# Group norm and attention over 32 images: the first image's statistics and evictions by channel tile, the value fold split around the first scores, the second image's statistics moved

### What does this kernel compute?

```python
h = group_norm(x, norm_w, norm_b)              # 8 groups of 32 channels, over 32x32 pixels
qkv = jnp.einsum('oc,bchw->bohw', qkv_w, h)
q, k, v = jnp.split(qkv, 3, axis=1)            # C = 256, N = 1024
attn = jnp.einsum('bnc,bcm->bnm', q, k) * C ** (-0.5)
attn = jax.nn.softmax(attn, axis=-1)
out = jnp.einsum('bnm,bmc->bnc', attn, v)
return x + jnp.einsum('oc,bchw->bohw', proj_w, out) + proj_b[None, :, None, None]
```

### What was edited?

- Image 0's statistics are made for each channel tile by itself: after `bn_aggr`, a TensorE product with a block-diagonal averaging matrix gives the group's moments on every channel, with eps added through `eps_column`; GpSimd takes the root for one tile at a time. Gain and shift are one multiply-add, done by ScalarE for the high part and by VectorE or ScalarE into `h_first` (the `probs` buffer) for the low part.
- `mixw` is folded, evicted and used one row tile at a time. The two first `mix` tasks are evicted as 128 columns (HEAD) and then the rest, and scores(0) waits for the heads.
- `valw` is folded into another PSUM bank: one half ahead of scores(0), the other behind it; its eviction follows the first exp and the first maximum.
- Image 1's statistics run in steps 0 and 1 behind the maxima, its group statistics in step 1 (they were in step 0), its scaling in step 3 (was 2), its high parts in steps 3 and 4 (were 2 and 3). GpSimd's low part of image 1 is one operation for a tile (was two). VectorE has two small operations more for each later image, and its low part is a plain subtract.
- 16 warm-up products, and 10 more behind the first group product (were 28).

```diff
-WARM = 28
+WARM = 16
+REWARM = 10
+HEAD = 128
         def norm_step(b):
-            return MEAN_STEP if b else 0
+            return MEAN_STEP if b else MEAN_STEP - 1
...
+            first_high(0, 0, first_hi_ready)
+            rest_scale(0)
+            first_high(1, 0, h_hi_ready)
+            for k in range(CT):
+                act.wait_ge(mixw_done, k + 1)
+                nc.scalar.mul(mixw_hi[:, k], ps_mixw[:, k], SCALE).then_inc(mixw_hi_ready, 1)
+            first_high(0, 1, first_hi_ready)
+            rest_scale(1)
+            first_high(1, 1, h_hi_ready)
             for task in PROLOGUE:
-                task_high(task)
-            act.wait_ge(valw_done, 1)
-            nc.scalar.copy(valw_hi[:], ps_fold[:, 1]).then_inc(fold_hi, 1)
+                head_high(task)
+            for task in PROLOGUE:
+                rest_high(task)
...
+                if g == 0:
+                    act.wait_ge(valw_done, 1)
+                    nc.scalar.copy(valw_hi[:], ps_valw).then_inc(valw_hi_ready, 1)
...
                 pool.wait_ge(h_hi_ready, CT * c + t + 1)
-                nc.gpsimd.tensor_tensor(here, here, bias, ALU.add).then_inc(biased, 1)
-                pool.wait_ge(biased, CT * POOL_NORMS.index(c) + t + 1)
-                nc.gpsimd.tensor_tensor(h_lo[:, c % 2, t, cols], here, h_hi[:, c % 2, t, cols].bitcast(F32),
+                nc.gpsimd.tensor_tensor(h_lo[:, c % 2, t], x_of(c)[:, t], h_hi[:, c % 2, t].bitcast(F32),
                                         ALU.subtract).then_inc(h_ready, 1)
...
+            first_half_stats(0, 0)
+            first_half_stats(0, 1)
+            first_moments(0)
+            first_variance(0)
+            first_half_stats(1, 0)
+            first_scale(0)
+            first_half_stats(1, 1)
+            first_moments(1)
+            first_norm(0)
+            first_variance(1)
+            first_low(0)
+            mixw_low(0)
+            first_scale(1)
+            first_norm(1)
+            mixw_low(1)
+            first_low(1)
             for t in range(CT):
-                channel_stats(0, t)
-            group_stats(0)
-            group_scale(0)
...
-            for t in range(CT):
-                channel_stats(1, t)
-            dve.wait_ge(fold_hi, 2)
-            nc.vector.tensor_tensor(valw_lo[:], ps_fold[:, 1], valw_hi[:].bitcast(F32),
-                                    ALU.subtract).then_inc(fold_lo, 1)
+                rest_low(t)
+            for task in PROLOGUE:
+                head_low(task)
+            for task in PROLOGUE:
+                rest_of_low(task)
...
                 if b + 1 < B:
-                    if b > 0 and 0 <= i - norm_step(b) + 2 < CT:
-                        channel_stats(b + 1, i - norm_step(b) + 2)
+                    for t in range(CT):
+                        if i == stats_step(b, t):
+                            channel_stats(b + 1, t)
                     if i == norm_step(b) + 2:
                         group_scale(b + 1)
                         for t in range(CT):
-                            centre(b + 1, t)
+                            scale(b + 1, t)
...
+                    if g == 0:
+                        pe.wait_ge(head_lo, k + 1)
+                    if g == 1:
+                        pe.wait_ge(task_lo, count[("mix", 0, k, 0)])
...
+            for t in range(CT):
+                nc.tensor.matmul(ps_stats[:, t, 0:3], averaging[:], eps_column[:], start=True, stop=False)
+            keep_warm(WARM)
+            group_first(0)
+            keep_warm(REWARM)
             pe.wait_ge(qk_loaded, DMA_INC)
-            fold(ps_fold[:, 0], 0, qkv_rows[:, CT:2 * CT]).then_inc(mixw_done, 1)
+            fold(ps_mixw, 0, 0, 0, qkv_rows[:, CT:2 * CT])
+            group_first(1)
+            fold(ps_mixw, 0, 1, 0, qkv_rows[:, CT:2 * CT]).then_inc(mixw_done, 1)
+            for t in range(CT):
+                last = fold(ps_mixw, 1, t, 0, qkv_rows[:, CT:2 * CT])
+            last.then_inc(mixw_done, 1)
+            first_mix()
             pe.wait_ge(v_loaded, DMA_INC)
             pe.wait_ge(proj_loaded, DMA_INC)
-            fold(ps_fold[:, 1], 2 * CT, projT).then_inc(valw_done, 1)
-            pe.wait_ge(fold_lo, 1)
-            first_mix()
+            for t in range(CT):
+                fold(ps_valw, 0, t, 2 * CT, projT)
...
                     scores(g)
+                if g == 0:
+                    for t in range(CT):
+                        last = fold(ps_valw, 1, t, 2 * CT, projT)
+                    last.then_inc(valw_done, 1)
```

More of the change, by code:

```diff
@@ L93, in attention_block @@
         valw_lo = sb("valw_lo", [P, CT, C], F32R)
-        warm = sb("warm", [P, P])
+        averaging = sb("averaging", [P, P])
+        eps_column = sb("eps_column", [P, 3])
+        first_stats = sb("first_stats", [P, CT, 3])
+        first_var = sb("first_var", [P, CT])
+        first_rstd = sb("first_rstd", [P, CT])
+        first_gain = sb("first_gain", [P, CT])
+        first_shift = sb("first_shift", [P, CT])
         x_sb = sb("x_sb", [P, CT, N])
@@ L121, in attention_block @@
         gain = sb("gain", [P, CT])
+        mu_gain = sb("mu_gain", [P, CT])
+        shift = sb("shift", [P, CT])
         neg_max = sb("neg_max", [P, 2])
@@ L150, in attention_block @@
         valw_done = sem("valw_done")
-        fold_hi = sem("fold_hi")
-        fold_lo = sem("fold_lo")
+        valw_hi_ready = sem("valw_hi_ready")
+        valw_lo_ready = sem("valw_lo_ready")
+        blank_ready = sem("blank_ready")
+        averaging_ready = sem("averaging_ready")
+        mixw_hi_ready = sem("mixw_hi_ready")
+        mixw_lo_ready = sem("mixw_lo_ready")
+        first_aggregated = sem("first_aggregated")
+        first_stats_ready = sem("first_stats_ready")
+        first_grouped = sem("first_grouped")
+        first_var_ready = sem("first_var_ready")
+        first_rstd_ready = sem("first_rstd_ready")
+        first_gain_ready = sem("first_gain_ready")
+        first_shift_ready = sem("first_shift_ready")
+        first_scaled = sem("first_scaled")
+        rest_scaled = sem("rest_scaled")
+        head_hi = sem("head_hi")
+        head_lo = sem("head_lo")
         bn_ready = sem("bn_ready")
@@ L349, in norm_high, with first_high, rest_scale, head_high @@
             def norm_high(c, t):
-                act.wait_ge(centred, CT * c + t + 1)
-                nc.scalar.activation(h_hi[:, c % 2, t], x_of(c)[:, t], ACT.Identity,
-                                     bias=gain_b[:, t:t + 1]).then_inc(h_hi_ready, 1)
+                act.wait_ge(normed, CT * (c - 1) + t + 1)
+                nc.scalar.copy(h_hi[:, c % 2, t], x_of(c)[:, t]).then_inc(h_hi_ready, 1)
+            def first_high(half, t, ready):
+                cols = slice(half * BANK, (half + 1) * BANK)
+                act.wait_ge(first_shift_ready, t + 1)
+                nc.scalar.activation(h_hi[:, 0, t, cols], x_sb[:, t, cols], ACT.Identity,
+                                     bias=first_shift[:, t:t + 1], scale=first_gain[:, t:t + 1]).then_inc(ready, 1)
+            def rest_scale(t):
+                cols = slice(BANK, N)
+                act.wait_ge(first_shift_ready, t + 1)
+                nc.scalar.activation(h_first[:, t, cols], x_sb[:, t, cols], ACT.Identity,
+                                     bias=first_shift[:, t:t + 1], scale=first_gain[:, t:t + 1]
+                                     ).then_inc(rest_scaled, 1)
+            def head_high(task):
+                act.wait_ge(task_done, count[task])
+                nc.scalar.copy(task_target(task, mix_hi, val_hi)[:, 0:HEAD], bank_of(task)[:, 0:HEAD]
+                               ).then_inc(head_hi, 1)
+            def rest_high(task):
+                act.wait_ge(head_lo, count[task])
+                nc.scalar.copy(task_target(task, mix_hi, val_hi)[:, HEAD:], bank_of(task)[:, HEAD:]
+                               ).then_inc(task_hi, 1)
             def split_high(g):
@@ L409, in _, with norm_low, first_root @@
         def _(pool):
-            def norm_low(c, t, cols=slice(0, N)):
-                here = x_of(c)[:, t, cols]
-                bias = gain_b[:, t:t + 1].broadcast_to(list(here.shape))
+            def norm_low(c, t):
                 pool.wait_ge(h_hi_ready, CT * c + t + 1)
-                nc.gpsimd.tensor_tensor(here, here, bias, ALU.add).then_inc(biased, 1)
-                pool.wait_ge(biased, CT * POOL_NORMS.index(c) + t + 1)
-                nc.gpsimd.tensor_tensor(h_lo[:, c % 2, t, cols], here, h_hi[:, c % 2, t, cols].bitcast(F32),
+                nc.gpsimd.tensor_tensor(h_lo[:, c % 2, t], x_of(c)[:, t], h_hi[:, c % 2, t].bitcast(F32),
                                         ALU.subtract).then_inc(h_ready, 1)
+            def first_root(t):
+                pool.wait_ge(first_var_ready, t + 1)
+                nc.gpsimd.tensor_tensor(first_rstd[:, t:t + 1], first_var[:, t:t + 1], minus_half[:], ALU.pow
+                                        ).then_inc(first_rstd_ready, 1)
```

(116 more changed lines are left out.)

43 lines of the change are left out of this document (25 added, 18 removed).

### What does the profiler show before the change?

How to read it: one execution, slowest core, us unless ns; L and a number is a source line. 1 busy time by engine, 2 the same in 40 slices (tenths; PEclk the granted TensorE clock), 3 DMA queues, 4 the chain that set the end, 5 groups by cost and what they waited for, 6 DMA issues and landing times.

```text
span 243.9 us, 3571 instructions; the slowest of 8 cores (242.4 to 243.9 us)
## 1 busy us (share of the span) xinstructions
PE 234.4 (96%) x1152; PEld 197.7 (81%) x1152; DVE 177.9 (73%) x252; ACT 131.6 (54%) x174; POOL 11.3 (5%) x13
## 2 busy tenths in 40 slices
PE   7888999988999999999999999999999999999995
PEld 7866888776888888888888888888888888888785
DVE  1579788899888875979788875979556955678331
ACT  2052568986757536585557536585565556654100
POOL 0000005800000000000000000000000000000000
PEclk9999999999999999999999999999999999999999
DMA  5930007577564319862675319352684368448741
GB/s 115 283 118 1 3 10 163 95 211 213 98 164 59 113 16 234 210 153 80 120 184 106 112 20 233 94 97 78 124 217 67 112 122 214 69 123 186 194 172 44
DMA packets 16929, 30.63 MB, mean 126 GB/s; under 512 B 1680, under 2 KB 3984, under 8 KB 16912
## 3 DMA queue, kind: packets, MB, share of 16 engines
q1 hardware_dynamic: 16768, 30.41, 51.7%
q10 hardware_dynamic: 144, 0.00, 0.0%
HBM read 9.44 MB, written 4.19 MB: 56 GB/s over the span
## 4 chain that ended last, share of the span: by engine, by line
PE 70%; DVE 9%; issue 8%; ACT 6%; DMA 4%; SPq 1%; DVEq 0%; POOL 0%; ACTq 0%; POOLq 0%
PE ps_out L599 10%; PE ps_out L600 10%; PE ps_out L601 10%; PE ps_scores L599 10%; PE ps_scores L601 9%; PE ps_scores L600 9%; PE ps_task L601 4%; PE ps_task L600 4%; PE ps_task L599 4%; DMA x_sb<-x 3%; DVE neg_max L490 2%; ACT probs L392 2%; DMA moved<-flipped 2%; DVE bn L441 1%; ACT pT_hi L361 1%
## 5 line engine op out<-in xcount | busy, mean ns | idle before, releaser
L392 ACT ACTIVATE probs<-ps_scores,neg_max 128x1024 f32<-128x1024 f32 x32 | 35.7, 1115 | 46.3 <-DVE neg_max L490 46.2
L490 DVE TENSOR_REDUCE neg_max<-ps_scores 128x1 f32<-128x1024 f32 x32 | 39.1, 1221 | 26.9 <-PE ps_scores L601 26.7
L599 PE MATMUL ps_scores<-h_hi,mix_hi 128*128 128x512 f32 x128 | 50.3, 393 | 2.4 <-DVE mix_lo L479 1.8
L399 ACT ACTIVATE probs<-probs,row_inv 128x1024 f32<-128x1024 f32 x32 | 36.9, 1154 | 28.0 <-DVE row_inv L495 27.8
L600 PE MATMUL ps_scores<-h_lo,mix_hi 128*128 128x512 f32 x128 | 49.9, 390 | 0.0
L601 PE MATMUL ps_scores<-h_hi,mix_lo 128*128 128x512 f32 x128 | 49.9, 390 | 0.0
L599 PE MATMUL ps_out<-pT_hi,val_hi 128*128 128x512 f32 (+1 forms) x112 | 43.0, 384 | 0.4 <-DVE pT_lo L485 0.4
L600 PE MATMUL ps_out<-pT_lo,val_hi 128*128 128x512 f32 (+1 forms) x112 | 42.9, 383 | 0.0
L601 PE MATMUL ps_out<-pT_hi,val_lo 128*128 128x512 f32 (+1 forms) x112 | 42.8, 382 | 0.0
L485 DVE TENSOR_TENSOR pT_lo<-moved,pT_hi 128x1024 fp32r<-128x1024 f32 x32 | 38.3, 1199 | 3.0 <-ACT pT_hi L361 3.0
L511 DVE STREAM_TRANSPOSE flipped<-probs 128x1024 f32<-128x1024 f32 x32 | 39.5, 1234 | 0.8 <-ACT probs L399 0.8
(11 more groups left out here) (63 smaller groups left out, 264.5 us busy)
## 6 DMA issues: line engine op xcount, KB each, us to landing
moved<-flipped SPq DMA_DIRECT2D x60, 256.0 KB, 4.7
y<-x SPq DMA_DIRECT2D x8, 512.0 KB, 7.3
out<-y SPq DMA_DIRECT2D x7, 512.0 KB, 5.4
x_sb<-x SPq DMA_DIRECT2D x2, 1024.0 KB, 7.0
x_sb<-x SPq DMA_DIRECT2D x4, 256.0 KB, 5.4
y<-x SPq DMA_DIRECT2D x1, 1024.0 KB, 10.8
moved<-flipped SPq DMA_DIRECT2D x8, 128.0 KB, 3.1
flipped<-qkv_w SPq DMA_DIRECT2D x1, 512.0 KB, 8.0
```

Source lines behind the costliest of these rows:

```text
L392: nc.scalar.activation(probs[:, s].rearrange("p (d j a) -> p d j a", d=QUARTERS, a=Q), by_quarter, ACT.Exp, bias=neg_max[:, s:s + 1], accu ...
L399: nc.scalar.mul(probs[:, s], probs[:, s], row_inv[:, s:s + 1]).then_inc(scaled, 1)
L490: nc.vector.tensor_reduce(neg_max[:, g % 2:g % 2 + 1], ps_scores[:, g % 2], AX_X, ALU.max, negate=True).then_inc(max_ready, 1)
L599: nc.tensor.matmul(dst, w_hi, m_hi, start=start, stop=False)
```

### What were the times without the change?

| what | before |
|---|---|
| time, median of 3 | 259.91 us (259.07 to 270.48) |
| profiled execution, span of the slowest core | 243.9 us |
| granted TensorE clock, all cores | 0.999 to 1.000 |
| busy, share of the span: TensorE, VectorE, ScalarE, GpSimd | 96%, 73%, 54%, 5% |
| TensorE busy, 10.00 to 16.00 us | 4.32 of 6.00 us |
| TensorE busy, 16.00 to 20.10 us | 3.01 of 4.10 us |
| TensorE busy, 20.10 to 31.00 us | 10.90 of 10.90 us |
| TensorE busy, 42.00 to 48.00, 48.00 to 54.00 us | 5.54, 5.31 of 6.00 us |
| TensorE busy, 54.00 to 62.00 us | 7.14 of 8.00 us |
| TensorE busy, 62.00 to 240.00 us | 177.60 of 178.00 us |
| last column piece of x that the statistics wait for lands | about 8.8 us |

### Faster or slower?

The kernel now needs 2.3% more time.

The kernel after took 265.58 us (median of 4, 265.3 to 267.37) against 259.75 us for the kernel before: 5.8 us slower, ratio 1.023, 95% interval 1.016 to 1.030: slower clear of the noise, with 2% inside the interval.

The account below looks back on a forecast made before the run. TensorE's queue was taken to bound the kernel, almost without a gap from 20.10 us. A 1.6 us later start less a 0.76 us wait gave about 0.8 us slower, 0.3 us likelier: 260.2 us, range 257.8 to 261.5.

Parts of the forecast that it names:

- the chain: Image 1's normalisation one step later: VectorE, ScalarE's copy, GpSimd ending near 51.0 us, TensorE going on near 51.1 us.
- 1.6 - 0.76 = 0.8 us: Whole kernel: 1.6 us later at TensorE's wait for GpSimd, less a 0.76 us wait that goes; about 0.8 us slower.
- 0.3 us: Whole kernel: the likelier slowdown, below the sum of about 0.8 us, as ScalarE may be a little earlier than reckoned.
- The late start of image 1's product: TensorE's wait for GpSimd at 49.48 us: over 3 us instead of 0.69, going on near 51.1 us, 1.6 us later.
- the forecast head start: Prologue: scores(0) start near 17.5 us instead of 20.10, 2.6 us won; 1.6 us after the fold, expected not to last.
- VectorE's row without a pause: VectorE busy without a pause from 25.5 us, image 1's statistics behind maxima 0 and 1; maximum 6 stays near 51.0 us.
- its copy of the second tile: ScalarE's copy for image 1's second tile moves from 43.41 to about 47.5 us.
- GpSimd's last operation: Image 1's low part: one operation of 2.4 us instead of two, ending near 51.0 us instead of 49.34.
- A wait reckoned at over 3 us: TensorE waits over 3 us for GpSimd's half, where it had waited 0.69 us at 49.48 us.
- The fold's second half: Second half of the value fold stands in TensorE's queue behind scores(0), giving back 1.0 us of the 2.6 us won.
- the 0.76 us wait ahead of the first scores of image 1: TensorE's wait at 55.95 us goes away, since its VectorE pieces are no later: 0.76 us won.
- The strongest way to the other side: If GpSimd's half is ready in time, 1.6 us are kept and waits of 0.69 and 0.76 us go: 256.8 us.

### Why was the prediction wrong?

It foresaw the chain and a small loss, and forecast 260.2 us (257.8 to 261.5), a change within 2%; measured were 265.58 us against 259.75 us.

**Main cause of the measured outcome.** Image 1's group statistics, scaling and high parts come one step later, so GpSimd finishes image 1's low parts at 53.93 instead of 49.34 us. TensorE waits 3.58 us for them (0.69 us before) and then loses 1.6 us at half clock. That single edit in the kernel before gives 251.3 against 245.2 us, 6.1 us slower; the whole change at full clock gives 251.8 against 245.5 us, 6.3 us slower. With the step, and image 1's statistics, put back in the kernel after, 3.5 of the 6.3 us come back.

**The sum by rows.** 4.60 us later at image 1's first product, + 1.6 us at half clock, - 0.76 us of a wait that goes = 5.4 us, and the first product with transposed scores does start 5.40 us later (65.90 against 60.50 us). Another 0.9 us comes in the loops behind it, where TensorE waits for nothing: from maximum 9 to maximum 31 the kernel after takes 148.50 us and the kernel before 147.62 us, on cores with the full clock there. Together 6.3 us, as measured at full clock; the first comparison, in which the 259.75 us of the kernel before point to lower clocks on both sides, had 5.8 us. The prediction had 1.6 - 0.76 = 0.8 us and then took 0.3 us. Three terms were at fault:

1. *The late start of image 1's product, put at 1.6 us, is 4.6 us.* Three parts:
   - Scores(0) start at 18.65 and not 17.5 us, 1.15 us of the forecast head start missing. In the new prologue the first tile's group product stands in TensorE's row behind 16 warm-up products: the moments are ready at 6.82 us, the product runs at 8.88 us. VectorE then takes the gain of tile 0 in front of the last statistics of tile 1, which begin at 10.76 us though they ended by 10.32 us before. No run took these apart. Maximum 1, which had waited 0.76 us for its scores, begins at 27.02 us, where VectorE's row without a pause was forecast from 25.5 us on, and maximum 6 runs at 52.75 and not 51.0 us.
   - ScalarE stood 0.88 us before the first transposed pair, and took it up at 43.96 us; the prediction named no wait there. With the part above, its copy of the second tile started at 49.41 and not 47.5 us.
   - GpSimd's last operation took 3.32 and not 2.4 us. In the kernel before it took 2.39 us, with none of VectorE's `pT_lo` pieces (low parts of the transposed scores) running when it began. This one was ready at 50.61 us while such a piece ran from 50.53 to 51.71 us. The extra 0.9 us is near the overlap of 1.1 us.
2. *The half clock was left out.* A wait reckoned at over 3 us was priced as idle time only. It costs 1.6 us more behind it; with ten spare products put into the wait, the four cores that escaped the clock of 0.81 were 1.7 us shorter.
3. *The later images were put at nothing.* The 0.9 us between maxima 9 and 31 (148.5 us) is in all four kernels with the rest of the change that were profiled at full clock there; with the later step alone they are 147.62 us apart, as before. Why TensorE is slower there is open.

**What held.** The fold's second half costs 1.0 us in TensorE's row; the 0.76 us wait ahead of the first scores of image 1 goes; VectorE hardly pauses from maximum 1 on (14.97 of 16.50 us busy from 27.00 to 43.50 us), though TensorE had no gap there either; GpSimd's wait is what TensorE meets in step 6. The head start is gone by the third maximum, as forecast: maxima 0, 1 and 2 begin at 21.87, 27.02 and 32.78 us, against 24.05, 28.56 and 32.26 us before. The way to the loss was right up to GpSimd; what follows the wait was missing from it, and the sizes were off. One reading was too generous: in the kernel before, the statistics of image 1 don't lie wholly in idle time, as maximum 0 begins at 24.05 us with VectorE busy right up to it, though its scores had ended at 23.07 us.

**The strongest way to the other side** (the head start is kept if GpSimd is in time, about 3 us faster) was tried: with the step and the statistics put back in the kernel after, the wait for GpSimd goes and the time is 248.0 against 245.2 us, still 1.0% slower. TensorE then waits 3.16 us one step on, for the low part of `mix`. TensorE's head start did not help here, as VectorE's row had not moved forward with it: on the same core its statistics of image 1 began at 20.28 us, against 19.90 us in the kernel before.

**The lower clock.** The spells at 0.81 in the profile after are not the loss: at full clock the difference is 6.3 us, against 5.8 us in the first comparison. Whether the change makes such spells likelier is open.

### What carries over to other kernels?

Before work is moved out of idle time ahead of a loop, follow the queue of every engine to the last step that consumes it: here a start 1.45 us earlier (0.7 us in the median of the cores) was paid for with one loop step more on a chain VectorE, ScalarE, GpSimd, TensorE, which was already 0.69 us late. Price a long wait of TensorE twice, as idle time and as the slower products behind it (0.43 against 0.23 us). Test such a change by its smallest part in the old kernel, and take that part out of the new one too: the one line alone cost 6.1 us, but with it (and the statistics' place) put back in the new kernel 2.8 of the 6.3 us stayed. Compare medians over the cores as well as the slowest core.

### What did the runs show of the hardware?

- A GpSimd operation with two SBUF inputs of 1024 columns is delayed by a VectorE operation with two SBUF inputs that began just ahead of it, and the other way round. GpSimd: 3.32 us with 1.1 us of overlap, 2.96 us with 0.7 us (the kernel after with ten spare TensorE products ahead of the wait for GpSimd), 2.47 us with 0.2 us, 2.39 to 2.42 us with none begun ahead of it. VectorE's `pT_lo`, 1.18 to 1.23 us with no GpSimd operation running at its start, took 1.30 us in the kernel before, where it was issued at 49.12 us and GpSimd ended at 49.34 us, and 1.59 us on core 3 of its repeat, where GpSimd ended 0.51 us after the issue:

```profile
46.39 2.39 POOL L417 TENSOR_TENSOR h_lo<-y,h_hi 128x1024 fp32r<-128x1024 f32 x1
...
48.27 1.59 DVE L485 TENSOR_TENSOR pT_lo<-moved,pT_hi 128x1024 fp32r<-128x1024 f32 x1
```

  The page "SBUF — State Buffer" of the Trainium skill (section "SBUF: two separate sides") says that the two share a port pair which the first to start holds for its whole instruction; these rows agree, each delay being 0.1 to 0.2 us short of the overlap.
- The clock at 0.81 came on all eight cores of the first profile after, in spells. In the kernel with the spare products it came on four cores only, from about 51 to about 210.5 us with TensorE still at work behind it, while the other four stood at 0.993 to 1.000. The kernel before held 1.00 in both profiles with TensorE 96 to 97% busy on all eight cores. The page "TensorE: Matmul & The Clock Gate" of the Trainium skill (section "Seeing it yourself") gives a limit of 13/16 of the clock for sustained dense work on three or more cores of a die. The level agrees, but in these two profiles dense work on eight cores did not bring it, and the measurement decides.
